# A fused attention and mixture-of-experts layer on one core: the token stage in another order, router columns in the first gate/up half, expert weights two by two, and the last stage's rows behind the third gather

## The edit

The lists of the engines get another order, and four pieces of data move:

- The transposes of the second norm's rows (`xf`), their copy on ACT and their low part on DVE stand first in each iteration, where they stood in its middle. The transposes of the next tile's first norm (`xn`) come behind the k product, and the rank matmul comes before the one on the probabilities and v.
- All 64 router columns are in the first half (2 x 176 + 64), the second half is 2 x 208. The choice of the top 6 comes before the second half's gating. On DVE the softmax sum and its reciprocal come before the output projection's bias, the low part of `xT` behind the output of the attention, and the gate's division last. The gate's exponential comes behind the copy of `xT` on ACT.
- The stores of `xf` and `h` are issued one iteration later, between the store of `o` and its load back.
- The weights of the first four experts are loaded two each in the second and the third of the draining iterations (i = 65 and 66), where it was one each in four (65 to 68).
- The loads of the first 8 groups of rows for the last stage are issued when the third expert's gather has landed.

```diff
@@ -62,6 +62,8 @@
 GU = SI + E // 2
+IA = (GU - E) // 2
+HALF = (slice(0, IA), slice(IA, SI))
@@ -203,7 +205,7 @@
         xfT = sb("xfT", [P, 2, KD, P], F32R)
-        th = sb("th", [P, 2, I])
+        th = sb("th", [P, SI])
         h = sb("h", [P, 2, SI])
@@ -308,7 +310,7 @@
         d_h = count("d_h", 4)
-        d_r = count("d_r", 9)
+        d_r = count("d_r", 8)
@@ -364,6 +366,14 @@
                             sp.dma_start(dst[g, b], src[64 * g:64 * g + 64, b]).then_inc(o_out.sem, 16)
+                if active(i - 6):
+                    sp.wait_ge(d_r.sem, d_r.at(i - 6))
+                    settle(sp)
+                    sp.dma_start(rows(xf_d, i - 6), xf[:, par, :]).then_inc(xf_out[par].sem, 16)
+                    sp.wait_ge(d_h.sem, d_h.at(i - 6))
+                    settle(sp)
+                    sp.dma_start(rows(h_d, i - 6), h[:, par]).then_inc(h_out[par].sem, 16)
+                if active(i - 3):
                     sp.wait_ge(o_out.sem, o_out.at(i - 3))
@@ -413,13 +423,6 @@
                         sp.dma_start(vbd[64 * b:64 * b + 64, 1 - par, :, b, :], src[b]).then_inc(v_in[1 - par].sem, 16)
-                if active(i - 5):
-                    sp.wait_ge(d_r.sem, d_r.at(i - 5))
-                    settle(sp)
-                    sp.dma_start(rows(xf_d, i - 5), xf[:, 1 - par, :]).then_inc(xf_out[1 - par].sem, 16)
-                    sp.wait_ge(d_h.sem, d_h.at(i - 5))
-                    settle(sp)
-                    sp.dma_start(rows(h_d, i - 5), h[:, 1 - par]).then_inc(h_out[1 - par].sem, 16)
                 if isinstance(i, int) and i == NT + 2:
@@ -495,6 +498,10 @@
                 normed = [xfT[:, :, n, :] for n in range(KD)]
+                if active(i - 5):
+                    pe.wait_ge(d_ln[2].sem, d_ln[2].at(i - 5))
+                    pe.wait_ge(a_pT.sem, a_pT.at(i - 3, 1))
+                    transposes(s0, [xf[:, 1 - par, n * P:(n + 1) * P] for n in range(KD)], pe_xfT)
                 if active(i - 2):
@@ -521,10 +528,6 @@
                     low(*latents, pe_lat)
-                if active(i - 5):
-                    pe.wait_ge(d_ln[2].sem, d_ln[2].at(i - 5))
-                    pe.wait_ge(a_pT.sem, a_pT.at(i - 3, 1))
-                    transposes(s0, [xf[:, 1 - par, n * P:(n + 1) * P] for n in range(KD)], pe_xfT)
                 if active(i - 1):
@@ -566,10 +569,6 @@
                     transposes(b3, [lat[:, n * P:(n + 1) * P] for n in range(2)], pe_latT)
-                if active(i + 1):
-                    pe.wait_ge(d_ln[0].sem, d_ln[0].at(i + 1))
-                    pe.wait_ge(a_kT.sem, a_kT.at(i - 2))
-                    transposes(b2, [xn[:, n * P:(n + 1) * P] for n in range(KD)], pe_xT)
                 if active(i - 2):
@@ -579,11 +578,19 @@
                     product(b6, [latT[:, 1 - par, :, 1, :]], [wck[:, :, 0, :]], d_latT, i - 1, pe_k)
+                if active(i + 1):
+                    pe.wait_ge(d_ln[0].sem, d_ln[0].at(i + 1))
+                    pe.wait_ge(a_kT.sem, a_kT.at(i - 2))
+                    transposes(b2, [xn[:, n * P:(n + 1) * P] for n in range(KD)], pe_xT)
+                if active(i - 5):
+                    pe.wait_ge(d_r.sem, d_r.at(i - 5, 6))
+                    pe.wait_ge(a_pT.sem, a_pT.at(i - 2))
+                    nc.tensor.matmul(rank_ps, chosen[:], tri[:], start=True, stop=True).then_inc(pe_rank.sem, 1)
+
                 if active(i - 2):
...
                     pe.wait_ge(d_h.sem, d_h.at(i - 5))
-                    pe.wait_ge(d_r.sem, d_r.at(i - 5, 2))
                     pe.wait_ge(v_in[par].sem, v_in[par].at(i - 2))
@@ -593,11 +600,6 @@
                     last.then_inc(pe_pv.sem, 1)
-                if active(i - 5):
-                    pe.wait_ge(d_r.sem, d_r.at(i - 5, 7))
-                    pe.wait_ge(a_pT.sem, a_pT.at(i - 2))
-                    nc.tensor.matmul(rank_ps, chosen[:], tri[:], start=True, stop=True).then_inc(pe_rank.sem, 1)
-
             pipeline(pe, iteration)
@@ -629,6 +631,10 @@
                     act.wait_ge(part_lo, len(parts))
+                if active(i - 5):
+                    act.wait_ge(pe_xfT.sem, pe_xfT.at(i - 5))
+                    act.wait_ge(pe_gu.sem, pe_gu.at(i - 6))
+                    copy(xfT[:, 0].rearrange("p k t -> p (k t)"), s0, a_xfT)
                 if active(i - 2):
@@ -640,17 +646,13 @@
                     spread(by_token, b3, a_kT, 0)
-                if active(i - 5):
-                    act.wait_ge(pe_xfT.sem, pe_xfT.at(i - 5))
-                    act.wait_ge(pe_gu.sem, pe_gu.at(i - 6))
-                    copy(xfT[:, 0].rearrange("p k t -> p (k t)"), s0, a_xfT)
                 if active(i - 2):
...
                     act.wait_ge(d_h.sem, d_h.at(i - 6))
-                    nc.scalar.activation(th[:, 0, :], b7[:, 0:I], ACT.Tanh, scale=0.5).then_inc(a_th.sem, 1)
+                    nc.scalar.activation(th[:, HALF[0]], b7[:, 0:IA], ACT.Tanh, scale=0.5).then_inc(a_th.sem, 1)
                 if active(i - 3):
@@ -658,7 +660,7 @@
                     act.wait_ge(d_h.sem, d_h.at(i - 6))
-                    nc.scalar.activation(th[:, 1, :], b4[:, 0:I], ACT.Tanh, scale=0.5).then_inc(a_th.sem, 1)
+                    nc.scalar.activation(th[:, HALF[1]], b4[:, 0:SI - IA], ACT.Tanh, scale=0.5).then_inc(a_th.sem, 1)
                 if active(i - 2):
@@ -668,10 +670,6 @@
                     copy(latT[:, par, 0].rearrange("p k t -> p (k t)"), b3[:, 0:2 * P], a_latT)
-                if active(i - 5):
-                    act.wait_ge(d_r.sem, d_r.at(i - 5, 4))
-                    nc.scalar.activation(ex[:], lg[:, 0:E], ACT.Exp, bias=ntop[:, 0:1],
-                                         accum_out=esum[:, 0:1]).then_inc(a_gate.sem, 1)
                 if active(i - 2):
@@ -682,13 +680,18 @@
                 if active(i - 5):
+                    act.wait_ge(d_r.sem, d_r.at(i - 5, 3))
+                    nc.scalar.activation(ex[:], lg[:, 0:E], ACT.Exp, bias=ntop[:, 0:1],
+                                         accum_out=esum[:, 0:1]).then_inc(a_gate.sem, 1)
+                if active(i - 5):
                     act.wait_ge(pe_rank.sem, pe_rank.at(i - 5))
...
                     copy(rank[:, 1 - par, :], rank_ps, a_rank)
-                if isinstance(i, int) and 0 <= i - NT - 1 < NW:
+                if isinstance(i, int) and 0 <= i - NT - 1 < 2:
                     act.wait_ge(pe_k.sem, pe_k.at(NT - 1))
                     settle(act)
-                    load_expert(act, i - NT - 1, i - NT - 1)
+                    for e in range(2):
+                        load_expert(act, 2 * (i - NT - 1) + e, 2 * (i - NT - 1) + e)
@@ -739,20 +742,24 @@
                 dve.wait_ge(h_out[1 - par].sem, h_out[1 - par].at(i - 7))
-                nc.vector.scalar_tensor_tensor(th[:, n, :], th[:, n, :], 1.0, b[:, 0:I], ALU.add,
+                m = SI - IA if n else IA
+                nc.vector.scalar_tensor_tensor(th[:, HALF[n]], th[:, HALF[n]], 1.0, b[:, 0:m], ALU.add,
                                                ALU.mult).then_inc(d_h.sem, 1)
...
                     dve.wait_ge(d_r.sem, d_r.at(i - 6))
-                nc.vector.tensor_copy(lg[:, n * 32:n * 32 + 32], b[:, 2 * I:GU]).then_inc(d_r.sem, 1)
+                    nc.vector.tensor_copy(lg[:, 0:E], b[:, 2 * IA:GU]).then_inc(d_r.sem, 1)
                 dve.wait_ge(d_h.sem, d_h.at(i - 5, 2 * n + 1))
-                nc.vector.scalar_tensor_tensor(h[:, 1 - par, n * I:(n + 1) * I], th[:, n, :], 0.5, b[:, I:2 * I], ALU.mult,
+                nc.vector.scalar_tensor_tensor(h[:, 1 - par, HALF[n]], th[:, HALF[n]], 0.5, b[:, m:2 * m], ALU.mult,
                                                ALU.mult).then_inc(d_h.sem, 1)
...
                     stats(0, xin[:, 1 - par, :], i + 1)
+                if active(i - 5):
+                    dve.wait_ge(a_xfT.sem, a_xfT.at(i - 5))
+                    low_part(xfT, s0, d_xfT)
                 if active(i - 4):
@@ -775,9 +782,6 @@
                     normalise(0, xn[:], xin[:, 1 - par, :], i + 1)
-                if active(i - 5):
-                    dve.wait_ge(a_xfT.sem, a_xfT.at(i - 5))
-                    low_part(xfT, s0, d_xfT)
                 if active(i - 1):
@@ -819,17 +823,29 @@
                 if active(i - 5):
-                    gated(i, par, 1, b4)
-                if active(i - 5):
-                    dve.wait_ge(d_r.sem, d_r.at(i - 5, 2))
+                    dve.wait_ge(d_r.sem, d_r.at(i - 5, 1))
                     settle(dve)
                     nc.vector.max(top[:], lg[:, 0:E]).then_inc(d_r.sem, 1)
-                    dve.wait_ge(d_r.sem, d_r.at(i - 5, 3))
+                    dve.wait_ge(d_r.sem, d_r.at(i - 5, 2))
                     nc.vector.tensor_scalar(ntop[:], top[:, 0:1], -1.0, None, ALU.mult).then_inc(d_r.sem, 1)
                     nc.vector.tensor_copy(rep[:, 0:TOPK], top[:, 0:TOPK]).then_inc(d_r.sem, 1)
-                    dve.wait_ge(d_r.sem, d_r.at(i - 5, 5))
```

(47 more changed lines are left out.)

## The program it belongs to

```python
# x: (4, 2048, 512); E = 64, K = 6, CAP = 128, I = 192, SI = 384
def attn(h):                       # 16 heads, DH = 32, DR = 16
    cq = h @ Wc + bc
    q  = concat([heads(cq @ Wcq + bcq), heads(cq @ Wqr + bqr)])     # rotated by token index in the source
    ckv = h @ Wckv + bckv
    k  = concat([heads(ckv @ Wck + bck), heads(h @ Wkr + bkr)])
    v  = heads(ckv @ Wv + bv)
    p  = softmax(einsum('bsid,bsjd->bsij', q, k) * SCALER)          # i, j: heads of one token
    return einsum('bsij,bsjd->bsid', p, v).reshape(b, s, 512) @ Wo + bo

def moe(xf):
    scores = softmax(xf @ gate_w.T)
    topk_w, topk_idx = top_k(scores, 6)
    # first 128 tokens of each expert, in order of tokens
    routed = scatter_add(w * ((silu(g) * u) @ down_proj))           # g, u = split(xf[tok] @ gate_up_proj)
    shared = silu(xf @ shared_gate_w.T) * (xf @ shared_up_w.T) @ shared_down_w.T
    return routed + shared

x = x + layernorm(attn(layernorm(x)))
x = x + layernorm(moe(layernorm(x)))
```

## Baseline

| | before |
|---|---|
| median of 3 runs | 2039.34 us (2036.21 to 2047.08) |
| the profiled execution | 2034.23 us, its span 2032.2 us |
| PE busy | 1816.6 us (89%) |
| DVE busy | 1490.3 us (73%) |
| ACT busy | 1038.9 us (51%) |
| POOL busy | 557.1 us (27%) |
| mean granted TensorE clock | 0.974 |
| PE busy in 200 to 1360 us (token stage) | 1086.4 of 1160 us, clock 1.00 |
| DVE busy in the same stretch | 962.8 us |
| PE busy in 1400 to 1440 us (from the token stage to the experts) | 16.0 of 40 us |
| DMA share in 200 to 1360 us, and in 1480 to 1860 us (experts) | 0.54, and 0.99 |

### One profiled run, no edit

One profiled execution on the slowest core, in us unless ns is written; L12 is line 12 of the kernel. 1 busy time (PEld: TensorE's weight loads), 2 busy tenths in 40 slices (PEclk: granted clock), 3 DMA queues, 4 the chain that ended last, 5 costly groups with the idle time before them and its releaser, 6 DMA issues. The chain is left out here.

```text
span 2032.2 us, 50014 instructions
## 1 busy us (share of the span) xinstructions
PE 1816.6 (89%) x14529; PEld 1423.7 (70%) x14529; DVE 1490.3 (73%) x3935; ACT 1038.9 (51%) x2257; POOL 557.1 (27%) x773
## 2 busy tenths in 40 slices
PE   5799999999999999999999999974899999988886
PEld 4678888888888887888888888864455555546664
DVE  6678888888888888888888888863444444429997
ACT  4555656666665656666665656651222323223333
POOL 1111212111121212111121212110344444427776
PEclk8899999999999999999999999997899999989998
DMA  5345555555555555555555555546999999979994
GB/s 188 72 122 147 132 148 133 149 128 130 144 131 150 130 147 132 145 133 134 145 127 149 128 149 132 136 133 192 338 294 288 298 288 309 292 197 395 404 394 174
DMA packets 540056, 384.01 MB, mean 189 GB/s; under 512 B 423848, under 2 KB 432168, under 8 KB 539944
## 3 DMA queue, kind: packets, MB, share of 16 engines
q1 hardware_dynamic: 519456, 324.99, 55.7%
q0 software_dynamic: 14336, 35.66, 7.5%
q10 hardware_dynamic: 6208, 22.68, 2.9%
HBM read 232.46 MB, written 150.63 MB: 189 GB/s over the span
## 5 line engine op out<-in xcount | busy, mean ns | idle before, releaser
L615 ACT COPY kT<-bank 48x256 f32<-48x256 f32 x512 | 308.7, 603 | 11.0
L890 POOL TENSOR_SCALAR ve<-mv 128x1 f32<-128x1 f32 x192 | 42.2, 220 | 893.6 <-DVE mv L725 893.6
L457 PE MATMUL bank<-wgu,xfT 128*128 128x416 f32 x512 | 193.2, 377 | 18.6 <-ACT xfT L615 18.2
L615 ACT COPY qT<-bank 48x256 f32<-48x256 f32 x512 | 187.8, 367 | 33.9 <-PE bank L450 23.0
L1097 PE MATMUL e_gu<-w,xgT 128*128 128x384 f32 x512 | 183.5, 502 | 15.4 <-DMA w<-w_ed 12.4
L458 PE MATMUL bank<-wgu,xfT 128*128 128x416 f32 x512 | 183.1, 358 | 0.0
L908 POOL TENSOR_TENSOR x<-yn,xres 128x512 f32<-128x512 f32 x64 | 81.6, 1275 | 238.5 <-DVE yn L729 238.5
L1097 PEld LDWEIGHTS e_gu<-w,xgT 128*128 128x128 f32 x512 | 92.9, 191 | 74.1 <-DMA w<-w_ed 9.9
L1258 DVE SCALAR_TENSOR_TENSOR tanh<-tanh,e_gu 128x192 f32<-128x192 f32 x64 | 22.7, 354 | 165.8 <-ACT tanh L1184 165.8
L1341 POOL DMA_INDIRECT acc_scratch<-eo,sidx x64 | 101.5, 1586 | 121.4 <-ACT eo L1180 105.9
L1120 PE MATMUL e_ps<-w,hidT 96*128 96x512 f32 x256 | 127.7, 621 | 1.6 <-ACT hidT L1172 0.9
(11 more groups left out here) (178 smaller groups left out, 4849.9 us busy)
## 6 DMA issues: line engine op xcount, KB each, us to landing
w<-w_eg SPq DMA_DIRECT2D x60, 768.0 KB
acc_scratch<-zero SPq DMA_DIRECT2D x130, 256.0 KB, 4.2
w<-w_ed SPq DMA_DIRECT2D x60, 384.0 KB
xf_scratch<-xf SPq DMA_DIRECT2D x64, 288.0 KB, 2.1
xin<-x SPq DMA_DIRECT2D x64, 256.0 KB, 3.0
v_scratch<-v SPq DMA_DIRECT2D x64, 256.0 KB, 3.7
vbd<-v_scratch SPq DMA_DIRECT2D x128, 128.0 KB, 3.3
o_scratch<-o SPq DMA_DIRECT2D x256, 64.0 KB, 2.3
```

Source lines behind the costliest of these rows:

```text
L457: nc.tensor.matmul(dst, a[:, 0], b[:, 0], start=(n == 0), stop=False)
L615: nc.scalar.copy(dst, src).then_inc(done.sem, 1)
```

## On the chip

Run time went down by 3.1%.

| | before | after |
|---|---|---|
| median | 2042.19 us (2036.21 to 2047.08, 4 runs) | 1978.37 us (1972.49 to 1986.46, 4 runs) |
| ratio, with its 95% interval | | 0.9691 [0.9644, 0.9739] |
| profiled execution, its span | 2034.23 us, 2032.2 us | 1972.49 us, 1970.5 us |
| one token iteration, mean of 50 (tiles 10 to 60) | 20.78 us | 19.87 us |
| PE idle per iteration, from 200 to 800 us | 1.22 us (35.1 of 600 us) | 0.39 us (11.8 of 600 us) |

The account below looks back on a forecast made before the run. The prediction took PE to bound the token stage, busy 1086.4 of 1160 us, so only its idle time could go. Sum: 2039 - 65 + 10 - 5 = 1979 us, range 1950 to 2018.

Parts of the forecast that it names:

- the three waits of 80 us in 1200: Token stage, PE: waits for attention output, probabilities' copy and xfT copy, 37.0 + 26.0 + 17.0 us; 65 would go.
- the output comes 1.5 us sooner: Token stage, DVE: softmax sum (1.21 us) no longer precedes attention output, about 1.5 us sooner, covering a 0.66 us mean wait.
- a new limit: Token stage: ACT must finish kT copies before the scores; 0.1 to 0.3 us an iteration returns, 6 to 18 us.
- 5 us from between the stages: Between token and expert stages: weights sooner and rows later save 3 us each, part returns; 5 us taken.
- some comes back: Expert stage: the later rows delay the fifth expert's weights, returning some of the 3 us saved by each change.
- 65 less 10: Token stage: 65 us of PE's waits saved, 10 us added back in the sum.

## Looking back

### Why the forecast of 1979 us came out, and which of its steps did not

- **The main cause.** The kernel is 3.1% faster because a token iteration takes 19.87 us in place of 20.78, 0.91 us less over 64 tiles, or 58 us of the spans' 61.7. PE (the matmul engine) does the same work; its idle time fell from 1.22 to 0.39 us an iteration. With the new order of the token stage alone, and both changes between the stages (weights two by two, rows behind the third gather) undone, the kernel took 0.9604 [0.9553, 0.9655] of the time before; with them it took 0.9691 [0.9644, 0.9739]. The order is the whole gain.

- **Which part of the order.** The largest is DVE's list. The attention output goes through memory and back to PE, 256 KB out and in, and its store must be issued soon after the matmul on the probabilities. Of the work that stood ahead of the output on DVE, the change puts 1.09 us behind it (the gate's division, 0.16 + 0.25, and the low part of xT, 0.68); the softmax sum (1.21) and its reciprocal (0.24) stay ahead, only further ahead. The store is issued 1.32 us behind that matmul in place of 2.25, and PE waits 0.1 us an iteration for the output in place of 0.5. With all of this put back in the old order and all else kept, the store came 2.86 us behind the matmul, PE waited 1.18 us an iteration, and the kernel took 1.0179 [1.0143, 1.0214] of the time before. That run holds more than the list: the gate's exponential had kept its new, late place on ACT, so that DVE stood 0.46 us an iteration waiting for it, which the kernel before did not. How much is left without this wait was not tried.

- **The smaller parts.** With PE's old order at the end of the iteration put back alone (the xn transposes and the rank matmul no longer laid over the copy of the probabilities), an iteration took 0.27 us more. With the xf piece back in the middle it took 0.16 more. Three kernels with the whole new order took 19.87, 19.90 and 19.98 us an iteration, so the first is a small effect and the second is hardly clear of the spread. These and the 1.40 us of the DVE list do not add up to 0.91, and the reason was not tested beyond the wait just named. The places of the router columns and of the stores of `xf` and `h` were not undone; from the store of the output to its load back it takes 4.29 us before and after.

- **Forecast: the three waits of 80 us in 1200 are PE's only idle time, and 65 of them go.** Right in the main. From 200 to 1300 us they fell from 63.4 to 5.7 us. The 80 held one wait of 6.8 us for the last tile's output as the pipeline drains; that one did not go, it grew to 10.5. The Trainium skill says in "Perfetto Trace Analysis", Optimization Strategies, that with PE waiting one should optimise the engines that block the critical path; the trace agrees: 0.83 of the 0.91 us an iteration is PE's idle time, and its work stayed nearly the same (1816.6 us busy before, 1813.3 after).

- **Forecast: the output comes 1.5 us sooner because the softmax sum, 1.21 us, no longer stands ahead of it.** The wrong piece. In the changed kernel the sum still stands ahead of the output, before the output projection's bias. With the sum alone put back just ahead of the output, DVE had the same work to do up to there, the store came only 0.15 us later (1.47 us behind the matmul), and an iteration took 0.13 us more. What did leave the work ahead of the output is the gate's division and the low part of xT, which the forecast did not name. The store came 0.93 us sooner, not 1.5. That covered a mean wait of 0.54 us in the steady stage all the same, so that the gain came out and the reason given for it did not.

- **Forecast: a new limit, 0.1 to 0.3 us an iteration, where the scores wait for the kT copies.** Right in mechanism and size: from 200 to 1250 us it is 14.5 us in 53 iterations, 0.27 us each. With the xf piece back in the middle this wait was gone and waits for `xfT` and `latT` of 0.31 us stood in its place. So the early xf piece moves PE's waits and takes none away.

- **Forecast: 5 us from between the stages.** Not so. Each of the two changes does the thing it was credited with and gives it back nearby. The weights of the first experts, loaded two by two, cut PE's wait at the border of the stages from 7.65 to 5.69 us, and lengthen the drain of the token stage by about 4 us, as the last tile's output goes through memory behind 2.3 MB of weights: PE waits 10.48 us for it, and 7.62 with one expert's weights at a time. The Trainium skill, "Trainium Kernel Development and Optimization", Key Constraints, says that transfers issued from SP, ACT and POOL all run on the same 16 DMA engines and interleave; the trace agrees: the weights are issued on ACT, and the stores and loads on SP slow down. The rows behind the third gather bring the first gather 3.6 us sooner (7.45 to 3.86 us from issue to use) and then stop PE for 10.96 us at the fifth expert, whose weights are queued behind 7.3 MB of rows and land after 21.4 us. The forecast had this as "some comes back"; the stall was three times what was gained. With the rows issued at once again the stall was gone (0.2 us in all for weights over the same stretch), and PE waited 6.1 us for the first gather.

- **Why the total was still met.** Two errors cancelled. By tile 61 of the token stage 62.9 us were saved, more than the 55 forecast for it (65 less 10), and from there to the end 1.2 us were lost again, where 5 were to be saved. 4.6 of the 62.9 us were saved before the first tile was through, as the pipeline fills, for which the forecast had no term. That the total of 61.7 us lies so near the 60 forecast is luck.

### What to carry to other kernels

In a pipeline where an engine is 94% busy, its idle time is a list of a few waits with a fixed size each; sum them, and for each ask what its releaser did just before. For a result that goes through memory, look at the whole list of its engine up to the store. Moving a piece within that list changes little when the engine has no pause there: the softmax sum, 1.21 us, was worth 0.15 us of the store's time. A piece put behind the store counts. And when a piece goes back or forth on one engine, move what it waits for on the other with it: the division put back without its exponential brought a wait of 0.46 us an iteration. A bulk load moved out of the way of one small transfer lands ahead of another: find the next small transfer behind it in the queue, here the fifth expert's weights, before moving it.

### What the runs showed of the hardware that was not expected

- The issue of a transfer on SP took longer with weights in flight that ACT had issued: the four stores of `o` took 4.34 us to issue behind two experts' weights, 2.73 us behind one expert's (in the kernel with the token order alone), and 2.63 us in the steady stage; one store of `xf` took 3.18 us, against 1.00 and 0.34. The first two figures are one case each, and in the kernel before four stores of `o` once took 3.27 us with no weights in flight.
- PE's granted clock stayed at 1.00 from 200 to 800 us, while PE's busy share there rose from 0.94 to 0.98.
